# Two GpSimd additions go between its decay products, VectorE copies one turned batch, chunk 0 has no state term

## The chip, the cores and the metric

One core of one Trainium2 chip runs the whole program. The metric is the device time of one execution in microseconds. Five engines work side by side, each on its own list of instructions in a fixed order, and they wait for each other at semaphores: TensorE (PE, its weight loads PEld), VectorE (DVE), ScalarE (ACT), GpSimd (POOL) and SyncE (SP), which here only starts DMAs. GpSimd works on SBUF; matmul results are in PSUM.

## The reference

The input x has 16 images of 64 channels by 32 x 32, in fp32. Two blocks are added to it one behind the other:

```
x = x + DCT2(group_norm(x))            # 32 groups of 2 channels, 32x32 cosine transform in both directions
x = x + mixer(group_norm(x))

mixer(u):                              # u as 1024 tokens of 64 channels
    z0, x0, z, xBC, dt = u @ in_proj_w.T
    dt  = softplus(dt + dt_bias)                       # 4 heads
    xs, Bm, Cm = silu(causal_conv4(xBC))               # 64 + 32 + 32 channels
    # for every head, token by token:
    h_t = h_(t-1) * exp(dt_t * A) + dt_t * xs_t (x) Bm_t
    y_t = h_t . Cm_t + D * xs_t
    y   = rms_norm(y * silu(z)) * norm_w
    out = concat(silu(z0) * x0, y) @ out_proj_w.T
    s   = sigmoid(relu(mean(out) @ se_w1 + b1) @ se_w2 + b2)
    return out * s
```

The state h starts at zero, so in the first chunk of tokens no state comes in from before it.

## The kernel before

**Tiling.** Two images stand together on the 128 partitions (2 x 64 channels), so there are 8 pairs, n = 0 to 7. The 1024 tokens of an image are 8 chunks of 128. The recurrence is computed by chunks: within a chunk as a product of a 128 x 128 matrix (Cm against Bm, `cbs`, times the decays between two tokens and for four heads, `gmat`) with x (`xdt`), and between chunks by a state that is carried (`st`), read through Cm and multiplied by the decay since the chunk's beginning (`e_ch`).

**The order.** Nothing is scheduled by a planner. Each engine has a hand-written list, a function `step(n, p)` that is issued for n = 0 to 6, and a list of its own for the last pair. Step n does the second half of pair n (convolution, chunks, output) and, in between, the first block and the projections of pair m = n + 1, with its gates (dt) near the end of the step.

**One step as the chain sees it.** TensorE: convolution of pair n (`project_xbc`, lines 913 and 914), transposes of both batches (`turn`, line 935: batch 0 into PSUM tile `bb`, batch 1 into `fa`), `cb` for batch 0 (line 949), the first transform of pair m (`dct1`, line 872, into `fa`), `cb` for batch 1, the chunk states (line 961), the output product of the pair before (1049, 1050), `decay_to(n, 0)` (line 988), decay differences `diff` (line 1009), the second transform (line 878), `decay_to(n, 1)`, `state_y` (line 975), and then the main part: 16 units v = 2 * chunk + batch. In it, TensorE makes the difference of the log decays, ScalarE its exp (line 751), and the product with `cbs` is made by VectorE (line 557), or for v = 3, 7, 11 and 15 by GpSimd (line 351); TensorE multiplies the result with `xdt` (line 1035). Interleaved with it are the norm of pair m (lines 857, 858, 402, 404, GpSimd's power of line 311, 409), ScalarE's u (line 694), the shift of u by DMA into `uu` (lines 244 to 247), and the projections (886, 895, 898).

**The end of a step.** VectorE turns dt (line 456) and runs the gates: g_v (458), g_na (462), then ScalarE's g_e (699), g_w (468), ScalarE's g_lw (703), and five more small instructions to g_a (488). ScalarE, in order, loads the table for silu (line 810) and applies it to z0 (line 713), which frees half a PSUM tile; then TensorE projects z into `fa` (line 903), its second half once VectorE has made `mlp` (line 507). VectorE's `gated_y` adds `td` to the chunk results (567). `td` is D * xs (ScalarE, line 757), and GpSimd adds to it the state's part, `e_ch`, in `direct_add(n, s)`, line 345, for either half s. In GpSimd's step these two additions are last:

```
main(n, 3)
main(n, 7)
norm(n + 1, 1)
main(n, 11)
main(n, 15)
direct_add(n, 0)
direct_add(n, 1)
```

In its list for the last pair they already stand between `main(7)` and `main(11)`.

**The turned batches.** ScalarE copies both from PSUM into `xbt` (line 730), with one semaphore, `xbt_ready`. VectorE multiplies them by g_dx (`x_decayed`, 520 and 524), GpSimd by g_dt (`x_dt`, line 336). GpSimd's `decay` copies part of `ex` into `st_dec` (line 324).

**Chunk 0.** `state_y` reads a tile of zeros, `st_none`, in place of a state for chunk 0; the exp (line 743) and the product (line 544) run over all columns of the half.

Of the kernel before, what the change touches and what calls it, by code (L numbers as in the profile page):

```python
# [86 lines left out]
def build(nc, x, const, weight, lrows, rrows, hrows, out):  # L87
# [3 lines left out]
    with ExitStack() as ctx:  # L91
# [49 lines left out]
        xd2 = sb("xd2", [P, 2, CHUNKS, CH])  # L141
        st_dec = sb("st_dec", [P, CH, LINKS])
        st = sb("st", [P, CH, LINKS])
        st_none = sb("st_none", [P, CH])
        cbs = sb("cbs", [P, 2, CHUNKS, CHUNK])

        gmat = [sb(f"gmat{i}", [P, HEADS, CHUNK]) for i in range(GMATS)]
# [30 lines left out]
        def by_head(t):  # L178
# [11 lines left out]
        zx_done, z0_ready, mlp_ready, z_done, z_ready, dt_done, dtv_ready, xbc_done, xbc_ready = (  # L190
            sem(n) for n in ("zx_done", "z0_ready", "mlp_ready", "z_done", "z_ready", "dt_done", "dtv_ready",
                             "xbc_done", "xbc_ready"))
        dtt_ready = sem("dtt_ready")
        ct_loaded = [sem(f"ct_loaded{b}") for b in range(2)]
        gate_step, gate_exp, gate_ready = sem("gate_step"), sem("gate_exp"), sem("gate_ready")
        gsum_done, ex_ready, part_step, part_ready, drows_loaded = (
# [101 lines left out]
        @block.gpsimd  # L298
        def _(pool):
            nc.gpsimd.memset(rms_eps[:, :], RMS_EPS)  # L300
            nc.gpsimd.memset(mhalf[:, :], -0.5).then_inc(res_free[0], 16)
            nc.gpsimd.memset(st_dec[:, :, :], 0.0).then_inc(res_free[1], 16)
            nc.gpsimd.memset(st_none[:, :], 0.0)
            nc.gpsimd.memset(st[:, :, :], 0.0)
            nc.gpsimd.memset(uu[:, :, :], 0.0).then_inc(zeroed, 1)
            pool.wait_ge(zeroed, 1)

            def norm(m, g):

                pool.wait_ge(var_ready, 2 * m + g + 1)  # L310
                nc.gpsimd.tensor_tensor(gs[g][:, 2:3], gs[g][:, 1:2], mhalf[:, 0:1], ALU.pow).then_inc(rstd_ready, 1)  # L311

            def residual(m, p):
                pool.wait_ge(dct_ready, m + 1)
                x1_new = x1[m % 3]
                nc.gpsimd.tensor_tensor(x1_new[:, :], x_in[p][:, :], x1_new[:, :], ALU.add).then_inc(x1_ready, 1)  # L316

            def decay(n):

                summed = n + 1  # L320
                pool.wait_ge(weight_loaded, 16)
                pool.wait_ge(ex_ready, summed)
                v = ex[0:STROWS, GCOLS:GCOLS + HEADS * CHUNKS].rearrange("p (h k) -> p h k", h=HEADS)
                nc.gpsimd.tensor_copy(  # L324
                    st_dec[0:STROWS, :, 1:LINKS].rearrange("p (h c) k -> p h c k", h=HEADS),
                    v[:, :, 1:LINKS].unsqueeze(2).to_broadcast([STROWS, HEADS, HDIM, LINKS - 1]))\
                    .then_inc(dec_ready, 1)

            def x_dt(n):

                pool.wait_ge(gate_ready, n + 1)
                for b in range(2):
                    pool.wait_ge(xd2_ready, 2 * n + b + 1)
                    for odd in range(2):
                        at = odd * (2 * HDIM + HDIM)
                        nc.gpsimd.tensor_tensor(xdt[:, b, :, :, at:at + HDIM], turned_x(b)[:, :, odd::2, :],  # L336
                                                per_head(g_dt[:, :], b)[:, :, odd::2, :], ALU.mult)\
                            .then_inc(xdt_ready, 1)

            def direct_add(n, s):  # L340

                cols = slice(s * HALF, (s + 1) * HALF)
                pool.wait_ge(xd_ready, 2 * n + 2)
                pool.wait_ge(t1_ready, 2 * n + s + 1)
                nc.gpsimd.tensor_tensor(td[:, cols], td[:, cols], e_ch[:, cols], ALU.add).then_inc(td_ready, 1)

            def main(n, v):

                i, b = divmod(v, 2)
                pool.wait_ge(l_ready, UNITS * n + v + 1)  # L350
                nc.gpsimd.tensor_tensor(gmat[v % GMATS][:, :, :], gmat[v % GMATS][:, :, :],  # L351
                                        cbs[:, b, i, :].unsqueeze(1).to_broadcast([P, HEADS, CHUNK]), ALU.mult)\
                    .then_inc(gp_ready, 1)

            def step(n, p):
                norm(n + 1, 0)
                decay(n)
                x_dt(n)
                residual(n + 1, 1 - p)
                main(n, 3)  # L360
                main(n, 7)
                norm(n + 1, 1)
                main(n, 11)
                main(n, 15)
                direct_add(n, 0)
                direct_add(n, 1)

            norm(0, 0)
            for b in range(2):
                nc.gpsimd.memset(ct[b][:, :], 0.0)  # L370
            nc.gpsimd.memset(xdt[:, :, :, :, :], 0.0).then_inc(zeroed, 1)
            pool.wait_ge(zeroed, 2)
            residual(0, 0)
            norm(0, 1)
            step(0, 0)
            for n in range(1, PAIRS - 1):
                step(n, n % 2)
            decay(PAIRS - 1)
            x_dt(PAIRS - 1)
            main(PAIRS - 1, 3)  # L380
            main(PAIRS - 1, 7)
            direct_add(PAIRS - 1, 0)
            direct_add(PAIRS - 1, 1)
            main(PAIRS - 1, 11)
            main(PAIRS - 1, 15)

        @block.vector
        def _(dve):
# [116 lines left out]
            def gated_mlp(m, p, s):  # L505
                dve.wait_ge(z0_ready, 2 * m + s + 1)
                nc.vector.tensor_tensor(mlp[p][:, s * HALF:(s + 1) * HALF], z0s[:, s * HALF:(s + 1) * HALF],
                                        (fa, bb)[s][:, 1, :], ALU.mult).then_inc(mlp_ready, 1)

            def cb(n):  # L510

                for s in range(2):
                    dve.wait_ge(cb_done, 4 * n + s + 1)
                    nc.vector.tensor_copy(cbs[:, 0, 4 * s:4 * s + 4, :].rearrange("p k i -> p (k i)"), bb[:, s, :])\  # L514
                        .then_inc(cbs0_ready, 1)

            def x_decayed(m):

                dve.wait_ge(ex_ready, m + 1)
                nc.vector.tensor_tensor(g_dx[:, :], g_dt[:, :], ex[:, 0:GCOLS], ALU.mult).then_inc(w_ready, 1)  # L520
                dve.wait_ge(w_ready, m + 1)
                for b in range(2):
                    dve.wait_ge(xbt_ready, 2 * m + b + 1)
                    nc.vector.tensor_tensor(by_head(xd2[:, b])[:, 0:LINKS], turned_x(b)[:, 0:LINKS],  # L524
                                            per_head(g_dx[:, :], b)[:, 0:LINKS], ALU.mult)\
                        .then_inc(xd2_ready, 1)
# [11 lines left out]
            def state_y(n):  # L538

                dve.wait_ge(e_ready, 2 * n + 2)  # L540
                for s in range(2):
                    cols = slice(s * HALF, (s + 1) * HALF)
                    dve.wait_ge(yi_done, 2 * n + s + 1)
                    nc.vector.tensor_tensor(e_ch[:, cols], ba[:, s, :], e_ch[:, cols], ALU.mult).then_inc(t1_ready, 1)

            def main(n, units):
                for v in units:
# [55 lines left out]
            def step(n, p, k):  # L603
# [4 lines left out]
                if later(n, 2):  # L608
                    out_gated(n - 2, p, k - 1)
                dct1(m)  # L610
                cb(n)
                x_decayed(n)
                dct2(m)
# [46 lines left out]
                step(n, n % 2, n // 2)  # L660
            step(PAIRS - 2, 0, PAIRS // 2 - 1)
            out_gated(PAIRS - 3, 1, PAIRS // 2 - 2)
            cb(PAIRS - 1)
            x_decayed(PAIRS - 1)
            y_norm(PAIRS - 2, 0)
# [13 lines left out]
        def _(act):  # L679
# [45 lines left out]
                                         bias=W[f"convb{b}"]).then_inc(xbc_ready, 1)  # L725

            def turn(m):
                for b in range(2):
                    act.wait_ge(xt_done, 2 * m + b + 1)
                    nc.scalar.activation(xbt[b][:, :, :].rearrange("p (a k) c -> p a (k c)", a=2),  # L730
                                         (bb, fa)[b][:, :, :], ACT.Copy).then_inc(xbt_ready, 1)

            def cb(n):

# [5 lines left out]
            def decay_exp(n, s):  # L740

                act.wait_ge(e_done, 2 * n + s + 1)
                nc.scalar.activation(e_ch[:, s * HALF:(s + 1) * HALF], bsm[:, :], ACT.Exp).then_inc(e_ready, 1)

            def main(n, units):
                for v in units:
# [104 lines left out]
        def _(pe):  # L851
# [15 lines left out]

            def dct1(m):
                pe.wait_ge(wt_ready, m + 1)
                pe.wait_ge(xbt_ready, 2 * m)  # L870
                for s in range(2):
                    last = mm(fa[:, s, :], C["dct"], wt[:, s * HALF:(s + 1) * HALF], start=True, stop=True)  # L872
                last.then_inc(dct1_done, 1)
# [65 lines left out]
            def cb(n, b):  # L939

                for s in range(2):
                    pe.wait_ge(ct_loaded[b], 16 * n + 16)
                    if b == 0:
                        pe.wait_ge(xbt_ready, 2 * n + 1)
                    else:
                        pe.wait_ge(cbs0_ready, 2 * n + s + 1)
                    for j in range(CHUNKS // 2):
# [17 lines left out]
            def state_y(n):  # L965
# [2 lines left out]
                if later(n):  # L968
                    pe.wait_ge(o_ready, 2 * n)
                for s in range(2):  # L970
                    for j in range(CHUNKS // 2):
                        i = s * CHUNKS // 2 + j
                        entering = st_none[:, :] if i == 0 else st[:, :, i - 1]
                        for b in range(2):
                            last = mm(ba[b * CH:(b + 1) * CH, s, j * CHUNK:(j + 1) * CHUNK], entering,  # L975
                                      ct[b][:, i * CHUNK:(i + 1) * CHUNK], start=True, stop=True)
                    last.then_inc(yi_done, 1)

            def decay_to(n, s):
# [3 lines left out]
                    pe.wait_ge(st_ready, n + 1)  # L983
                else:
                    pe.wait_ge(e_ready, 2 * n + 1)
                for b in range(2):
                    v = b * CHUNKS + s * CHUNKS // 2
                    last = mm(bsm[b * CH:(b + 1) * CH, :], head_rows[:, :],
                              lrow[0][:, v:v + CHUNKS // 2, :].rearrange("p k j -> p (k j)"), start=True, stop=True)
                last.then_inc(e_done, 1)  # L990

            def diff(n, v):
# [250 lines left out]
```

## Time and profile before

| what | value |
|---|---|
| median of 3 runs | 425.99 us (423.5, 425.99, 428.57) |
| the profiled execution | 424.42 us |
| its span, first to last instruction | 422.5 us |
| busy share of TensorE, VectorE, ScalarE, GpSimd | 85%, 65%, 59%, 30% |
| share of the chain that ended last | PE 62%, DVE 15%, ACT 15%, issue 4%, DMA 2%, POOL 1% |
| line 903 on the chain, two steps in a row | starts at 174.23 and 220.65 us |
| mean granted clock of TensorE | 0.972 of full |

A row of the chain of waits has the start in us, the duration in us, and engine, tile and line; "issue" is time in which nothing that the profile shows was waited for. A row of the timeline has start and duration in us, engine and line, operation, the tile written and those read, shapes, a count where several alike are merged, and in brackets how long the engine sat idle before and who released it. A row about a line's instructions has the count and the shortest, median and longest duration in ns, and the first and last start in us. Starts and ends of adjoining matmuls overlap in the timeline, since their ends are modelled.

### The profile page before, as it was taken

How to read it: one execution, taken by the hardware profiler on the slowest of the kernel's cores; microseconds unless marked ns; L12 is line 12 of the kernel's file. 1: busy time of each engine (PE TensorE's matmuls, PEld its weight loads, DVE VectorE, ACT ScalarE, POOL GpSimd, SP SyncE). 2: the span in 40 equal slices, each digit the busy share in tenths (PEclk: the TensorE clock that was granted, in tenths of full speed). 3: DMA queues.
4: the chain of work that ended last, by engine and by line, in shares of the span. 5: the costliest groups of instructions: out<-in, count | busy, mean ns of one | idle time of the engine just before them, and what ended most of it. 6: DMA issues, size and time to landing. Idle time of an engine off the chain costs nothing.

```text
span 422.5 us, 7226 instructions
## 1 busy us (share of the span) xinstructions
PE 357.4 (85%) x2784; PEld 206.1 (49%) x2784; DVE 274.6 (65%) x520; ACT 247.8 (59%) x402; POOL 126.6 (30%) x125
## 2 busy tenths in 40 slices
PE   0439987899899998899889998899889989996753
PEld 0114664456544754466544754366545654473421
DVE  1434467956777757955887757865796678652742
ACT  1104747566755957576756775675756675575352
POOL 2320036303450235203540335013630345031320
PEclk9977999999999999999999999999999999999688
DMA  8925100601051101411060203211040204020101
GB/s 280 180 69 149 28 13 2 151 12 28 0 129 36 47 31 33 118 31 60 2 150 14 76 2 82 69 35 55 2 102 17 73 1 101 14 73 4 51 0 50
DMA packets 23664, 25.04 MB, mean 59 GB/s; under 512 B 18768, under 2 KB 18768, under 8 KB 23632
## 3 DMA queue, kind: packets, MB, share of 16 engines
q1 hardware_dynamic: 23632, 24.60, 22.2%
q8 instruction: 22, 0.36, 0.4%
q14 instruction: 10, 0.08, 0.1%
HBM read 8.74 MB, written 4.19 MB: 31 GB/s over the span
## 4 chain that ended last, share of the span: by engine, by line
PE 62%; DVE 15%; ACT 15%; issue 4%; DMA 2%; POOL 1%; SPq 0%; DVEq 0%; ACTq 0%; POOLq 0%
PE bb L949 7%; PE fa L913 7%; PE fa L914 7%; DVE gmat L557 4%; PE ba L1049 4%; PE fa L872 4%; PE fa L878 4%; PE fa L903 4%; PE ba L1043 4%; PE ba L1050 3%; PE ba L975 3%; PE bsm L961 2%; DVE stats L392 2%; ACT u L694 2%; ACT gmat L751 2%
## 5 line engine op out<-in xcount | busy, mean ns | idle before, releaser
L557 DVE TENSOR_TENSOR gmat<-bb,cbs 128x512 f32<-128x512 f32 x64 | 42.1, 681 | 37.1 <-ACT bb L751 37.0
L351 POOL TENSOR_TENSOR gmat<-gmat,cbs 128x512 f32<-128x512 f32 x32 | 40.7, 1270 | 38.7 <-ACT gmat L751 38.7
L1035 PE MATMUL ba<-gmat,xdt 128*32 128x128 f32 x1024 | 40.9, 284 | 5.4 <-POOL gmat L351 5.4
L751 ACT ACTIVATE bb<-bb 128x512 f32<-128x512 f32 x64 | 35.0, 575 | 12.2 <-PE bb L1009 12.2
L311 POOL TENSOR_TENSOR gs<-gs,mhalf 128x1 f32<-128x1 f32 x16 | 8.8, 548 | 104.7 <-DVE gs L404 104.7
L316 POOL TENSOR_TENSOR x<-x_in,x 128x1024 f32<-128x1024 f32 x8 | 18.9, 2366 | 60.6 <-DVE x L447 60.6
L1035 PEld LDWEIGHTS ba<-gmat,xdt 128*32 128x32 f32 x1024 | 25.4, 111 | 22.6 <-issue 22.5
L1009 PE MATMUL bb<-rrow,lrow 128*128 128x256 bf16 x128 | 23.0, 285 | 13.6 <-DVE gmat L557 13.0
L913 PE MATMUL fa<-uu,conv_w 128*128 128x512 f32 x64 | 34.1, 614 | 0.0
L949 PEld LDWEIGHTS bb<-ct,xbc 128*128 128x128 f32 x256 | 30.4, 192 | 6.8 <-issue 6.7
L949 PE MATMUL bb<-ct,xbc 128*128 128x128 f32 x256 | 31.8, 277 | 1.7 <-ACT xbt L730 1.7
L914 PE MATMUL fa<-uu,conv_w 128*128 128x512 f32 x64 | 32.6, 591 | 0.0
L724 ACT ACTIVATE xbc<-fa,wgt 128x512 f32<-128x512 f32 x32 | 21.9, 683 | 15.9 <-PE fa L914 15.8
L336 POOL TENSOR_TENSOR xdt<-xbt,g_dt 128x256 f32<-128x256 f32 x32 | 28.4, 916 | 7.1 <-DVE xd L524 7.1
L514 DVE COPY cbs<-bb 128x512 f32<-128x512 f32 x16 | 11.1, 692 | 23.9 <-PE bb L949 23.9
L776 ACT ACTIVATE o<-ba 128x512 f32<-128x512 f32 x16 | 9.6, 597 | 28.3 <-PE ba L1050 28.3
L751 ACT ACTIVATE bsm<-bsm 128x512 f32<-128x512 f32 x32 | 18.4, 576 | 10.2 <-PE bsm L1009 10.2
L324 POOL COPY st_dec<-ex 96x384 f32<-96x384 f32 x8 | 4.0, 501 | 67.9 <-ACT ex L708 67.9
L903 PE MATMUL fa<-u,wgt 128*128 128x512 f32 x32 | 15.8, 615 | 9.3 <-ACT z0s L713 9.3
L557 DVE TENSOR_TENSOR gmat<-bsm,cbs 128x512 f32<-128x512 f32 x32 | 21.9, 684 | 1.3 <-ACT bsm L751 1.1
L694 ACT ACTIVATE u<-x,gs 128x1024 f32<-128x1024 f32 x8 | 9.9, 1241 | 18.8 <-DVE gs L409 18.8
L872 PE MATMUL fa<-wt,cst 128*128 128x512 f32 x32 | 17.0, 656 | 4.6 <-DVE wt L433 4.6
(134 smaller groups left out, 774.7 us busy)
## 6 DMA issues: line engine op xcount, KB each, us to landing
uu<-u SPq DMA_DIRECT2D x32, 256.0 KB, 4.3
x_in<-in_x SPq DMA_DIRECT2D x8, 512.0 KB, 5.5
out<-res SPq DMA_DIRECT2D x8, 512.0 KB, 2.7
rrow<-in_rrows SPq DMA_DIRECT2D x4, 512.0 KB, 8.5
ct<-xbc SPq DMA_DIRECT2D x16, 128.0 KB, 2.3
lrow<-in_lrows SPq DMA_DIRECT2D x2, 512.0 KB, 10.0
wgt<-in_weight SPq DMA_DIRECT2D x1, 867.0 KB, 6.8
lrow<-part SPq DMA_DIRECT2D x48, 16.0 KB
```

The lines of the kernel that those rows point to most:

```text
L336: nc.gpsimd.tensor_tensor(xdt[:, b, :, :, at:at + HDIM], turned_x(b)[:, :, odd::2, :], per_head(g_dt[:, :], b)[:, :, odd::2, :], ALU.mult)\
L351: nc.gpsimd.tensor_tensor(gmat[v % GMATS][:, :, :], gmat[v % GMATS][:, :, :], cbs[:, b, i, :].unsqueeze(1).to_broadcast([P, HEADS, CHUNK]) ...
L557: nc.vector.tensor_tensor(gmat[v % GMATS][:, :, :], diff_banks[v % 4].rearrange("p (h i) -> p h i", h=HEADS), cbs[:, b, i, :].unsqueeze(1) ...
L724: nc.scalar.activation(xbc[b][:, s * HALF:(s + 1) * HALF], fa[:, s, :], ACT.Silu, bias=W[f"convb{b}"]).then_inc(xbc_ready, 1)
L751: nc.scalar.activation(decays, diff_banks[v % 4], ACT.Exp).then_inc(l_ready, 1)
L872: last = mm(fa[:, s, :], C["dct"], wt[:, s * HALF:(s + 1) * HALF], start=True, stop=True)
L903: mm(fa[:, s, :], W["z"], u[:, s * HALF:(s + 1) * HALF], start=True, stop=True).then_inc(z_done, 1)
L913: mm(fa[:, s, :], conv_w[:, b, 0, :], uu[:, b, s * HALF + 2:s * HALF + 2 + HALF], start=True, stop=False)
L914: mm(fa[:, s, :], conv_w[:, b, 1, :], uu[:, b, s * HALF:s * HALF + HALF], start=False, stop=True)\
L949: last = mm(bb[:, s, j * CHUNK:(j + 1) * CHUNK], xbc[b][:, t], ct[b][:, t], start=True, stop=True)
L1009: last = mm(diff_v[:, :, cols], lrow[half][:, b * CHUNKS + i, :], rrow[:, :, b * CHUNKS + i, cols], start=True, stop=True)
L1035: last = mm(ba[r:r + 2 * HDIM, s, j * CHUNK:(j + 1) * CHUNK], xdt[:, b, i, pair, odd * 2 * HDIM:(odd + 1) * 2 * HDIM], gmat[(2 * i + b) % ...
```

## The change

GpSimd: in `step`, `direct_add(n, 0)` moves behind `main(n, 7)` and `direct_add(n, 1)` behind `main(n, 11)`. VectorE: a new `turn(m)`, behind `dct1(m)` in the step, copies batch 1 from `fa` into `xbt[1]` and increments a semaphore of its own, `xbt1_ready`; ScalarE copies batch 0 only. Waits for `xbt_ready` are recounted or go to the new semaphore. Chunk 0: its state matmuls are not issued, the exp, the matmul of `decay_to` and the product skip its 128 columns, and `e_ch` is zeroed there once at the start in place of `st_none`. The diff, without the lines that only declare:

```diff
-            nc.gpsimd.memset(st_none[:, :], 0.0)
+            nc.gpsimd.memset(e_ch[:, 0:CHUNK], 0.0)
...
                 main(n, 7)
+                direct_add(n, 0)
                 norm(n + 1, 1)
                 main(n, 11)
+                direct_add(n, 1)
                 main(n, 15)
-                direct_add(n, 0)
-                direct_add(n, 1)
...
+            def turn(m):
+
+                dve.wait_ge(xt_done, 2 * m + 2)
+                nc.vector.tensor_copy(xbt[1][:, :, :].rearrange("p k c -> p (k c)"),
+                                      fa[:, :, :].rearrange("p a f -> p (a f)")).then_inc(xbt1_ready, 1)
...
-                    dve.wait_ge(xbt_ready, 2 * m + b + 1)
+                    dve.wait_ge((xbt_ready, xbt1_ready)[b], m + 1)
...
                 for s in range(2):
-                    cols = slice(s * HALF, (s + 1) * HALF)
+                    skip = (1 - s) * CHUNK
+                    cols = slice(s * HALF + skip, (s + 1) * HALF)
                     dve.wait_ge(yi_done, 2 * n + s + 1)
-                    nc.vector.tensor_tensor(e_ch[:, cols], ba[:, s, :], e_ch[:, cols], ALU.mult).then_inc(t1_ready, 1)
+                    nc.vector.tensor_tensor(e_ch[:, cols], ba[:, s, skip:], e_ch[:, cols], ALU.mult)\
+                        .then_inc(t1_ready, 1)
...
                 dct1(m)
+                turn(n)
                 cb(n)
...
             def turn(m):
-                for b in range(2):
-                    act.wait_ge(xt_done, 2 * m + b + 1)
-                    nc.scalar.activation(xbt[b][:, :, :].rearrange("p (a k) c -> p a (k c)", a=2),
-                                         (bb, fa)[b][:, :, :], ACT.Copy).then_inc(xbt_ready, 1)
+                act.wait_ge(xt_done, 2 * m + 1)
+                nc.scalar.activation(xbt[0][:, :, :].rearrange("p (a k) c -> p a (k c)", a=2),
+                                     bb[:, :, :], ACT.Copy).then_inc(xbt_ready, 1)
...
                 act.wait_ge(e_done, 2 * n + s + 1)
-                nc.scalar.activation(e_ch[:, s * HALF:(s + 1) * HALF], bsm[:, :], ACT.Exp).then_inc(e_ready, 1)
+                skip = (1 - s) * CHUNK
+                nc.scalar.activation(e_ch[:, s * HALF + skip:(s + 1) * HALF], bsm[:, skip:], ACT.Exp)\
+                    .then_inc(e_ready, 1)
...
                 pe.wait_ge(wt_ready, m + 1)
-                pe.wait_ge(xbt_ready, 2 * m)
+                pe.wait_ge(xbt1_ready, m)
...
                 for s in range(2):
-                    for j in range(CHUNKS // 2):
+                    for j in range(1 - s, CHUNKS // 2):
                         i = s * CHUNKS // 2 + j
-                        entering = st_none[:, :] if i == 0 else st[:, :, i - 1]
                         for b in range(2):
-                            last = mm(ba[b * CH:(b + 1) * CH, s, j * CHUNK:(j + 1) * CHUNK], entering,
+                            last = mm(ba[b * CH:(b + 1) * CH, s, j * CHUNK:(j + 1) * CHUNK], st[:, :, i - 1],
                                       ct[b][:, i * CHUNK:(i + 1) * CHUNK], start=True, stop=True)
...
+                skip = 1 - s
                 for b in range(2):
                     v = b * CHUNKS + s * CHUNKS // 2
-                    last = mm(bsm[b * CH:(b + 1) * CH, :], head_rows[:, :],
-                              lrow[0][:, v:v + CHUNKS // 2, :].rearrange("p k j -> p (k j)"), start=True, stop=True)
+                    last = mm(bsm[b * CH:(b + 1) * CH, skip * CHUNK:], head_rows[:, :],
+                              lrow[0][:, v + skip:v + CHUNKS // 2, :].rearrange("p k j -> p (k j)"),
+                              start=True, stop=True)
```

## Rows read from the trace of the kernel before

**Rows 1.** Chain of waits, end of step 4: start us, duration us, what.

```profile
215.38 0.61 DVE g_v L458
...
216.01 1.21 DVE g_na L462
...
217.53 0.88 DVE g_w L468
...
220.00 0.61 ACT z0s L713
...
223.28 1.06 PE fa L913 x2
```

**Rows 2.** Instructions of three gate lines: shortest/median/longest ns, first and last start.

```profile
L458 DVE TENSOR_TENSOR g_v<-dt_turned,wgt x8: 261/597/601, 34.2 to 354.7; 128x64 f32<-128x64 f32 x8
...
L462 DVE SCALAR_TENSOR_TENSOR g_na<-g_v x8: 226/1198/1201, 34.5 to 355.3; 128x64 f32<-128x64 f32 x8
...
L468 DVE TENSOR_SCALAR g_w<-g_e x8: 195/870/872, 35.0 to 356.8; 128x64 f32<-128x64 f32 x8
```

**Rows 3.** Timeline, GpSimd in the main part of step 4.

```profile
207.54 1.27 POOL L351 TENSOR_TENSOR gmat<-gmat,cbs 128x512 f32<-128x512 f32 x1 [0.78 <-ACT gmat L751]
...
210.56 0.55 POOL L311 TENSOR_TENSOR gs<-gs,mhalf 128x1 f32<-128x1 f32 x1 [1.76 <-DVE gs L404]
...
211.47 1.28 POOL L351 TENSOR_TENSOR gmat<-gmat,cbs 128x512 f32<-128x512 f32 x1 [0.36 <-ACT gmat L751]
...
214.62 1.27 POOL L351 TENSOR_TENSOR gmat<-gmat,cbs 128x512 f32<-128x512 f32 x1 [1.87 <-ACT gmat L751]
...
215.85 2.50 POOL L345 TENSOR_TENSOR td<-td,e_ch 128x512 f32<-128x512 f32 x2
```

**Rows 4.** Timeline, last shift of u and two projections, step 4.

```profile
215.68 0.60 SPq L247 DMA_DIRECT2D uu<-u  x1
...
218.31 1.02 PE L898 MATMUL bb<-u,wgt 128*128 128x512 f32 x2
...
220.65 1.98 PE L903 MATMUL fa<-u,wgt 128*128 128x512 f32 x4 [1.32 <-ACT z0s L713]
```

**Rows 5.** Chain of waits, TensorE behind the output product, step 4.

```profile
198.81 0.34 PE bsm L988 x2
...
199.69 1.72 PE fa L878 x4
...
201.74 1.89 PE ba L975 x31
```

**Rows 6.** DMAs of line 247, the last of the four shifts of u.

```profile
DMA to landing us min/median/max: 3.7/5.2/6.3
```

**Rows 7.** Durations (as rows 2): additions, VectorE's products in one tile, GpSimd's products xdt.

```profile
L345 POOL TENSOR_TENSOR td<-td,e_ch x16: 1263/1270/1276, 76.6 to 399.2; 128x512 f32<-128x512 f32 x16
...
L557 DVE TENSOR_TENSOR gmat<-bb,cbs x64: 636/682/693, 61.0 to 403.9; 128x512 f32<-128x512 f32 x64
...
L336 POOL TENSOR_TENSOR xdt<-xbt,g_dt x32: 637/897/1172, 55.0 to 380.3; 128x256 f32<-128x256 f32 x32
```

**Rows 8.** Timeline, the turned batches and what follows, step 4.

```profile
186.86 1.09 PE L935 MATMUL fa<-cst,xbc 128*128 128x128 f32 x8
...
187.99 1.02 ACT L730 ACTIVATE xbt<-fa 128x1024 f32<-128x1024 f32 x1
...
189.33 0.69 DVE L514 COPY cbs<-bb 128x512 f32<-128x512 f32 x1 [2.04 <-PE bb L949]
...
190.02 1.88 PE L872 MATMUL fa<-wt,cst 128*128 128x512 f32 x4
```

**Rows 9.** Timeline, the last pair: g_dx and the state products.

```profile
376.09 0.46 DVE L520 TENSOR_TENSOR g_dx<-g_dt,ex 128x64 f32<-128x64 f32 x1
...
377.85 1.53 PE L961 MATMUL bsm<-xd,xbt 128*32 128x64 f32 x28 [0.40 <-issue]
```

**Rows 10.** Timeline, ScalarE's exp of the third decay difference, step 4.

```profile
204.00 0.58 ACT L751 ACTIVATE bsm<-bsm 128x512 f32<-128x512 f32 x1 [0.44 <-PE bsm L1009]
```

More of the change, by code:

```diff
@@ L143, in build @@
         st = sb("st", [P, CH, LINKS])
-        st_none = sb("st_none", [P, CH])
         cbs = sb("cbs", [P, 2, CHUNKS, CHUNK])
@@ L192, in build @@
                              "xbc_done", "xbc_ready"))
-        dtt_ready = sem("dtt_ready")
+        dtt_ready, xbt1_ready = sem("dtt_ready"), sem("xbt1_ready")
         ct_loaded = [sem(f"ct_loaded{b}") for b in range(2)]
@@ L662, in _ @@
             out_gated(PAIRS - 3, 1, PAIRS // 2 - 2)
+            turn(PAIRS - 1)
             cb(PAIRS - 1)
@@ L943, in cb @@
                     if b == 0:
-                        pe.wait_ge(xbt_ready, 2 * n + 1)
+                        pe.wait_ge(xbt_ready, n + 1)
                     else:
```

## The prediction, made before the changed kernel ran

> **What bounds the kernel now.** I read the table of busy shares first: TensorE leads with 85%, but no engine is busy throughout, so shares don't say which wait counts. The chain of waits does. One part of each repetition is not TensorE work: behind the last products of a pair the chain runs through single small steps of VectorE and ScalarE (g_v, g_na, g_w, a table load behind it, z0s), and only then does TensorE go on with the z projection of line 903 and the convolution of line 913 [rows 1]. From there to the end of the state products TensorE is nearly unbroken.
>
> Second, the durations of those small steps. They have 64 elements a partition, and each has one odd instruction among its eight: g_v lasts 261 ns once and 597 ns otherwise, g_na 226 and 1198, g_w 195 and 870 [rows 2]. The fast one of each is the first (34 to 35 us), ahead of step 0, where GpSimd has nothing to do. In a loop step GpSimd runs its fourth decay product from 214.62 for 1.27 us and then its two additions from 215.85 for 2.50 us [rows 3]. g_v (215.38, 0.61) ends at 215.99, 0.10 behind the product's end at 215.89; g_na (216.01, 1.21) ends at 217.22, just behind the end of the first addition at about 217.1; g_w (217.53, 0.88) ends at 218.41, 0.06 behind the second's end at 218.35 [rows 1, 3]. So these VectorE instructions read and write SBUF only, and each is held until the GpSimd instruction beside it has ended. By the Trainium skill, page "GPSIMD Engine Reference", section "Key points", GpSimd shares its SBUF interfaces with VectorE and contends with VectorE instructions in a 2-port mode or with two SBUF inputs; by that rule, the trace agrees, since g_v and g_na have two SBUF inputs and g_w is fp32 from SBUF to SBUF with one.
>
> **Part 1: the additions move.** In steps 0 to 6 one addition now stands behind the second GpSimd product, ahead of the power of the norm, and the other behind the third product. In the last step the order was already like that and stays. Their data (t1 and xd of the same step) is finished ahead of the second product, so both start as the queue lets them.
>
> What comes free: g_na goes from 1.20 to 0.23 us (0.97) and g_w from 0.87 to 0.20 (0.67), 1.65 us together [rows 2]. g_v stays at 0.60, as the fourth product keeps its place. z0s, which starts at 220.00 and lasts 0.60, then ends at 218.95 instead of 220.60 [rows 1]. What is late next is TensorE itself: its pair of line 898 starts at 218.31 [rows 4], and such a pair takes the queue 0.86 (0.43 a matmul, four of line 878 in 1.72 [rows 5]), so the queue reaches line 903 at 219.17. That start moves from 220.65 to 219.17: 1.48 us. The low bound is the idle time that the trace puts ahead of line 903, 1.32 [rows 4]; the high one is 1.65.
>
> Line 903's four matmuls take 1.98 us where four back to back cost 1.72 (0.43 each); the 0.26 between is the second half's wait for VectorE's gated product mlp, which follows z0s. With z0s 1.65 earlier and TensorE only 1.48, that product ends by about 219.7 and is wanted at 219.17 + 0.86 = 220.03, so I take the 0.26 too. Part 1: 1.48 + 0.26 = 1.74 us a step, between 1.32 and 1.91. Next, the convolution's matmuls start at 223.28 less 1.74 = 221.54 [rows 1]. They need the shifted copies of u; the last of these is issued at 215.68 [rows 4] and lands 5.2 us later at the median, 220.9, which still is in time, but at the longest, 6.3 us, it is 222.0 [rows 6].
>
> What it costs at the new places. The second product starts at 207.54 and lasts 1.27 [rows 3], so the first addition ends at 208.81 + 1.27 = 210.08, and the power behind it starts at 210.56 today, when VectorE releases it: 0.48 us of cover, the power being queued behind the addition and ScalarE's u behind the power. The second addition runs between the third product (211.47 and 1.28, so 212.75) and the fourth, which starts at 214.62: 1.27 us of work in 1.87. Beside the additions now stand VectorE's decay products. They have one operand in PSUM, and 64 of them lie between 636 and 693 ns, although a GpSimd product runs beside many of them [rows 7]. The additions themselves vary only from 1263 to 1276 ns [rows 7]. I cost the new places at nothing; if the 0.48 is overrun, the excess goes to every step.
>
> **Part 2: VectorE copies the second turned batch.** A copy of 128x512 from PSUM takes 0.69 us [rows 8]; one of 128x1024 costs between that and twice that, 1.38. As most of it is columns it is nearest the upper end, and I take 1.3. It can start when TensorE's second eight transposes are done (186.86 + 1.09 = 187.95). VectorE is then free: it waits 2.04 us until 189.33 for the first product of cb [rows 8]. So the copy ends at about 189.28, inside that wait, and TensorE's first transform, which now waits for it, starts at 190.02 [rows 8]. Cost 0; by the upper end it ends at 189.36 and pushes cb's first copy by 0.03 us, a copy that TensorE waits for only behind the transform, so still nothing. Without that cover a copy would cost its length. ScalarE loses 1.02 us of work, its table load and ex come that much earlier, but VectorE takes ex up only behind its second cb copy, so in the loop that yields nothing.
>
> GpSimd's copy into st_dec follows ex, and moves off the g_dx of VectorE, which at 0.46 us is longer than a free 64-element product. In the last step TensorE waits 0.40 us for what follows g_dx [rows 9]: against the 226 ns of a free g_na about 0.23 us, once.
>
> **Part 3: chunk 0 without a state term.** It takes away 4 of 32 matmul records of line 975, 1.89 us for 31, so 0.061 each: 0.24. The first pair of line 988 goes from 512 to 384 columns: at most a quarter of 0.34, 0.085 [rows 5]. ScalarE's exp and VectorE's product on chunk 0 shrink by a quarter of a 128x512 piece too (0.15 each, by the 0.58 of a decay exp [rows 10]). TensorE is in one piece from the state products to the third decay difference, and ScalarE, idle for 0.44 before it takes that difference at 204.00, can follow [rows 10]. I take 0.30 a step, between 0 (swallowed by a GpSimd product behind the residual addition) and 0.35. In the last step the shortened exp and product lie on the chain as well: with g_dx and its own 0.30 I take 0.5 us in all beyond the loop, rather low.
>
> **The sum.** Seven steps by 1.74 + 0.30 = 14.3 us, and 0.5 at the end: 14.8. The profiled execution took 424.42 us, span 422.5 and 1.9 around it: 409.6. The median of the three runs, 425.99, is 1.57 above it (they lie between 423.5 and 428.57), so against the median the forecast is 411.2 us, 3.5% less.
>
> **Rivals.** (a) The shifted copies of u land too late for the earlier convolution: at their longest landing 0.44 us a step comes back, 3.1 us, 414.3. For it: TensorE's demand comes 1.74 nearer. Against it: the median landing leaves 0.6. Chance 0.08.
>
> (b) The long g_na and g_w are not GpSimd's doing but come from the steps' own dependencies. Then only part 3 and the end remain, 2.6 us: 423.4, no change that can be told. Against it stand three pairs of equal end times and the three fast first instances. Chance 0.04.
>
> (c) The hold moves along: the additions hold the decay products beside them to their end, about 1 us at each place, and 14.8 less 7 x 2 is nothing: 425.2. Against it is the maximum of 693 ns. VectorE's decay products have one SBUF input only, and by the rule of that page of the Trainium skill they don't contend; the trace agrees for the products of GpSimd, no run here shows it for its additions. Chance 0.04.
>
> (d) Slower: an addition stretches itself when VectorE works beside it, as GpSimd's xdt products do (637 ns at best, 1172 at worst [rows 7]), and the power of the norm queues behind it. The cover is 0.48 and the gain of a step 2.04, so it decides at an addition of 1.27 + 0.48 + 2.04 = 3.8 us. At 4.2 us the power is 0.4 late beyond the gain, and the second addition delays the fourth product and so g_v by about as much: 7 x 0.8 = 5.6 us, 431.6. The stretch of xdt, 1.84 times, would make the addition 2.3 us, which costs 0.55 a step and gives 415. Chance of slower 0.03, of the mild form 0.05.
>
> The forecast itself keeps 0.76. The range goes from 407.5 (the high ends 1.91 and 0.35, 16.3 us in all, and the runs' own spread) to 417 (part 1 at 1.32, part 3 at 0, which gives 9.7 us and 416.3), and takes in (a) and the mild (d). About 1% is what a measurement of this kernel can tell from no change; faster by more: 0.89, within it 0.08, slower 0.03.
>
> **What would show it.** In the profile after: g_na about 0.23 and g_w about 0.20 us in every step, g_v unchanged; no idle time of TensorE ahead of line 903; each repetition of the loop about 2.0 us shorter; GpSimd's power of the second norm still starting right behind its release; the new VectorE copy at about 1.3 us inside the wait for cb; 28 records of the state product a step. I am wrong if g_na and g_w stay long, if the decay products or the additions grow, or if the convolution begins to wait for the copies of u.

## The result, and the profile after

The changed kernel takes 409.74 us in the median of 4 runs (408.92 to 410.45); the kernel before has 424.75 us in the median of 4 (422.31 to 428.57). The ratio is 0.966, with a 95% interval of 0.962 to 0.970. The profiled execution took 410.45 us, its span 408.7 instead of 422.5: 13.8 us less, where 14.8 were forecast.

The chain of waits from the end of the fourth pass of the loop to the end of the fifth, to be held against [rows 1] and [rows 5], whose "step 4" is the fourth pass, n = 3 (start us, duration us, what; line 913 is now the z projection, 984 the state product, 761 the decay exp):

```profile
213.15 1.72 PE fa L913 x4
...
240.34 1.66 PE ba L984 x27
...
242.37 0.58 ACT bsm L761
...
255.78 1.06 PE bb L905 x2
256.84 0.86 PE bb L908 x2
257.70 1.72 PE fa L913 x4
```

g_v, g_na, g_w, the table load and z0s have left the chain. TensorE goes from line 908 to line 913 without a gap, and its share of the chain went from 62% to 75%. The state product has 27 records there in 1.66 us (28 in the timeline), where it had 31 in 1.89. Two starts of the z projection in a row are 257.70 - 213.15 = 44.55 us apart, where they were 46.42: 1.87 us a step. This distance ("the loop" below) is the measure for all that follows. From the second z projection of a profile on it is the same from pass to pass to 0.02 us, with one exception that is told with the third addition; the first pass is 3 to 4 us shorter in every profile. Whole runs of one kernel differ by more than 1%.

The three gate lines, as in [rows 2] (count, shortest/median/longest ns, first and last start):

```profile
L457 DVE TENSOR_TENSOR g_v<-dt_turned,wgt x8: 261/596/603, 34.0 to 342.8; 128x64 f32<-128x64 f32 x8
...
L461 DVE SCALAR_TENSOR_TENSOR g_na<-g_v x8: 224/225/226, 34.3 to 343.5; 128x64 f32<-128x64 f32 x8
...
L467 DVE TENSOR_SCALAR g_w<-g_e x8: 194/195/195, 34.8 to 344.0; 128x64 f32<-128x64 f32 x8
```

g_na and g_w are short in all eight pairs; g_v is as it was. The timeline of the fifth pass shows GpSimd at its new places, and what follows them, as [rows 3] and [rows 4] did:

```profile
247.13 1.27 POOL L344 TENSOR_TENSOR td<-td,e_ch 128x512 f32<-128x512 f32 x1
...
248.94 0.55 POOL L310 TENSOR_TENSOR gs<-gs,mhalf 128x1 f32<-128x1 f32 x1 [0.53 <-DVE gs L403]
...
251.09 1.28 POOL L344 TENSOR_TENSOR td<-td,e_ch 128x512 f32<-128x512 f32 x1
...
252.99 1.26 POOL L350 TENSOR_TENSOR gmat<-gmat,cbs 128x512 f32<-128x512 f32 x1 [0.63 <-ACT gmat L761]
...
256.72 0.60 ACT L722 ACTIVATE z0s<-fa 128x512 f32<-128x512 f32 x1
...
257.37 0.36 PEld L913 LDWEIGHTS fa<-u,wgt 128*128 128x128 f32 x2 [0.50 <-ACT z0s L722]
257.53 1.88 PE L913 MATMUL fa<-u,wgt 128*128 128x512 f32 x4
```

Both additions end before what is queued behind them is released: GpSimd is idle for 0.53 us ahead of the power and 0.63 us ahead of the fourth product. z0s ends at 257.32. TensorE's weight load for line 913 still waits for it, but its products don't: they start at 257.53, right behind those of line 908. So z0s has about 0.2 us of room left and no more.

### The profile page after: what moved, and what is told of

Read it like the earlier page. It is cut to its first block, busy times and chain, and to the rows that moved or that the text cites. A ratio compares the mean times of both kernels' runs of the same rounds, so it can differ in the third digit from the quotient of the medians.

```text
span 408.7 us, 7162 instructions
## 1 busy us (share of the span) xinstructions
PE 353.4 (86%) x2752; PEld 205.3 (50%) x2752; DVE 269.5 (66%) x528; ACT 240.4 (59%) x394; POOL 126.7 (31%) x125
## 4 chain that ended last, share of the span: by engine, by line
PE 75%; DVE 10%; ACT 7%; issue 3%; POOL 2%; DMA 2%; SPq 0%; DVEq 0%; POOLq 0%
PE bb L959 7%; PE fa L923 7%; PE fa L924 7%; PE ba L1046 6%; PE ba L1060 4%; PE fa L882 4%; PE fa L888 4%; PE ba L1054 4%; DVE gmat L564 4%; PE ba L1061 3%; PE fa L913 3%; PE ba L984 3%; PE bb L1020 3%; PE bsm L971 3%; DVE stats L391 2%
## 5 line engine op out<-in xcount | busy, mean ns | idle before, releaser
L335 POOL TENSOR_TENSOR xdt<-xbt,g_dt 128x256 f32<-128x256 f32 x32 | 28.4, 915 | 13.1 <-DVE xd L529 13.1
L344 POOL TENSOR_TENSOR td<-td,e_ch 128x512 f32<-128x512 f32 x16 | 20.4, 1276 | 0.0
L1020 PEld LDWEIGHTS bb<-rrow,lrow 128*128 128x128 bf16 x128 | 8.9, 99 | 22.7 <-DVE gmat L564 19.1
```

What stands on the lines that cost most here:

```text
L1020: last = mm(diff_v[:, :, cols], lrow[half][:, b * CHUNKS + i, :], rrow[:, :, b * CHUNKS + i, cols], start=True, stop=True)
```

## The experiments

My theory: a VectorE instruction without an operand in PSUM is held until the GpSimd instruction beside it has ended; the two additions did that to g_na and g_w, ahead of ScalarE's table load, and this is 1.6 of the 1.9 us a step. Rivals: it is the relief of ScalarE, or TensorE's shorter work, or that the additions come early enough for `gated_y`.

**Each part alone.** The first run has only the new order on GpSimd:

```diff
                 main(n, 7)
+                direct_add(n, 0)
                 norm(n + 1, 1)
                 main(n, 11)
+                direct_add(n, 1)
                 main(n, 15)
-                direct_add(n, 0)
-                direct_add(n, 1)
```

> The kernel before with the new order of GpSimd's additions alone. My theory (VectorE's SBUF-only gate steps are held by the additions): g_na 0.23 and g_w 0.20 us in every step, 1.59 us a step (1.49 at the start of line 903, 0.10 inside it), 7 x 1.59 = 11.1 us, span about 411.4, ratio to before 0.974. The rival (the gain comes from ScalarE's relief or from TensorE's shorter work in step): g_na stays at 1.2 us or the ratio stays above 0.99.

Measured: 415.13 us, ratio 0.981 (0.976 to 0.985), span 412.2. Its chain of waits:

```profile
169.63 1.72 PE fa L903 x4
...
214.47 1.72 PE fa L903 x4
```

44.84 us, 1.58 less than before. The last z projection starts 359.93 - 348.98 = 10.95 us earlier than in the kernel before, where 11.1 were expected. The ratio is above the 0.974 I gave, which lies just outside the interval: from the last z projection to the end this profiled execution took 412.2 - 348.98 = 63.2 us, that of the kernel before 422.5 - 359.93 = 62.6 (the section on what was not expected comes back to this).

The second has only VectorE's copy: the new `turn` on VectorE behind `dct1`, ScalarE's for batch 0 alone, and the recounted waits, as in the diff above.

> The kernel before with VectorE's copy of the second turned batch alone. My theory: the 1.22 us copy lies inside the wait for the first product of cb, and only the last pair gains (g_dx free of GpSimd's copy, 0.25 us): span 422.2, ratio 1.00. The rival (ScalarE's relief is what counts) expects 1 us a step, ratio 0.982; one who sees the copy on the path expects 1.003 or more.

Measured: ratio 1.001 (0.997 to 1.005). Two starts of the z projection are 220.92 - 174.50 = 46.42 us apart, unchanged. The relief of ScalarE is worth nothing in the loop, and the copy costs nothing. Where the copy lies shows best in the timeline of the changed kernel, as [rows 8]:

```profile
226.65 1.22 DVE L512 COPY xbt<-fa 128x1024 f32<-128x1024 f32 x1 [0.70 <-PE fa L945]
...
227.98 0.69 DVE L519 COPY cbs<-bb 128x512 f32<-128x512 f32 x1
...
228.68 1.88 PE L882 MATMUL fa<-wt,cst 128*128 128x512 f32 x4
...
229.49 0.22 DVE L525 TENSOR_TENSOR g_dx<-g_dt,ex 128x64 f32<-128x64 f32 x1
```

It ends at 227.87, 0.11 before the first copy of `cbs` and 0.81 before the transform that waits for it. g_dx is down from 0.46 to 0.22 us, since GpSimd's copy into `st_dec` now runs ahead of it. In the last pair that counts: in both profiles with the copy TensorE's wait of 0.40 [rows 9] is 0.15, here in the changed kernel:

```profile
364.20 1.53 PE L971 MATMUL bsm<-xd,xbt 128*32 128x64 f32 x28 [0.15 <-issue]
```

The third leaves out chunk 0's state term alone (the hunks of `decay_exp`, `decay_to` and both `state_y`).

> The kernel before with chunk 0's state term left out alone. My theory: 0.28 us a step of TensorE, on the chain in all 8, and 0.25 us more in the last pair: 2.5 us, span 420.0, ratio 0.994. The rival (swallowed by GpSimd's third-unit product, which waits for the residual addition): under 1 us, ratio 0.998 or more.

Measured: 421.96 us, ratio 0.996 (0.993 to 0.999), span 420.1. The loop is 264.44 - 218.31 = 46.13 us, 0.29 less than before. So the parts add up: 1.58 + 0.00 + 0.29 = 1.87, what the changed kernel has. The rival by which a GpSimd product swallows it falls. That the span is nearly the 420.0 expected is luck in part: up to the first z projection this execution was 39.08 - 37.92 = 1.2 us shorter than the one before, and behind the last one 0.8 us longer.

**Is it the place in the queue or the collision?** Here the additions stay last in GpSimd's step of the kernel before and start even later:

```diff
                 main(n, 15)
+                pool.wait_ge(gate_ready, n + 2)
                 direct_add(n, 0)
                 direct_add(n, 1)
```

> The kernel before; the two additions stay last in GpSimd's step, but wait for the last gate step of the next pair (gate_ready), so that they run behind g_v to g_a. My theory (only the collision counts, not the place in the queue): g_na 0.23, g_w 0.20, a product of the gated y or two delayed by up to 1.3 us with room behind them; span 411.5 to 412.5, ratio 0.974 to 0.977. The rival (the additions have to be early because gated_y waits for them) expects most of the gain gone, ratio 0.99 or more.

Measured: 414.52 us, ratio 0.979 (0.974 to 0.984), span 411.1; the loop is 256.22 - 211.39 = 44.83 us, as with the new order. The span is a little under the range I gave and the ratio a little over it; this execution was 39.08 - 35.99 = 3.1 us shorter ahead of the first z projection and 2.6 us longer behind the last than that of the kernel before, so its span says less than the loop. Timeline, end of the fourth pass:

```profile
210.87 2.49 POOL L345 TENSOR_TENSOR td<-td,e_ch 128x512 f32<-128x512 f32 x2 [2.92 <-DVE g_a L489]
211.04 0.69 DVE L508 TENSOR_TENSOR mlp<-z0s,fa 128x512 f32<-128x512 f32 x1 [0.24 <-ACT z0s L714]
...
212.25 0.69 DVE L568 TENSOR_TENSOR td<-td,ba 128x512 f32<-128x512 f32 x1 [0.52 <-POOL td L345]
...
212.97 0.95 DVE L571 TENSOR_TENSOR yg<-td,zs 128x512 f32<-128x512 f32 x1
```

The additions now make VectorE wait 0.52 us for td, and hold yg (0.95 instead of 0.69), a product of two SBUF tiles; mlp, with one operand in PSUM, runs beside them at 0.69. None of this is on the chain. To delay the additions is worth as much as to advance them, so their place in GpSimd's queue is not the cause, and the rival by which `gated_y` needs them early falls.

**One addition back.** In the changed kernel only `direct_add(n, 1)` goes behind `main(n, 15)` again.

> The changed kernel with only its second addition back behind the fourth product. My theory (a VectorE instruction without PSUM operands is held to the end of the GpSimd instruction beside it): g_v stays at 0.60, g_na is held by the one addition and goes from 0.23 to about 1.2 us, g_w stays at 0.20; z0s ends 0.95 later, 0.2 of which TensorE's own queue covers, and the second half of the z projection waits again, 0.1: the loop goes from 44.55 to about 45.4 us. A rival by which only two additions in a row hurt, or only their sum counts: half of 1.58, 45.3, but with both steps a bit longer.

Measured: 417.1 us, in a single execution; the loop is 216.79 - 171.32 = 45.47 us, 0.92 more than in the changed kernel. Timeline:

```profile
212.66 1.27 POOL L344 TENSOR_TENSOR td<-td,e_ch 128x512 f32<-128x512 f32 x1
...
212.82 1.20 DVE L461 SCALAR_TENSOR_TENSOR g_na<-g_v 128x64 f32<-128x64 f32 x1
...
214.34 0.20 DVE L467 TENSOR_SCALAR g_w<-g_e 128x64 f32<-128x64 f32 x1 [0.32 <-ACT g_e L708]
```

g_na, 0.23 us of work, ends at 214.02, 0.09 behind the addition's end at 213.93; g_w, with no GpSimd instruction beside it, is at 0.20. g_v stays at 0.60. Each is held by the one instruction that it meets. The loop alone would not tell this from the rival's 45.3; the durations do, since by the rival both steps would be somewhat longer.

**Which instructions are held.** Again the kernel before, the additions last, but waiting for g_w only (`gate_step` at 8n + 10), so that they run beside the rest of the gates.

> The kernel before, with the two additions last in GpSimd's step but waiting until g_w has been written, so that they run beside the gate steps that follow: g_t, the reciprocal, the second product, g_lp, g_dt and g_a, all without PSUM operands. My theory: g_na 0.23 and g_w 0.20, g_t (two SBUF inputs) and the reciprocal or its next step held to the ends of the two additions, and mlp, which stands behind them in VectorE's queue, late by about 1.3 us; z0s is on time, but the second half of the z projection waits: the loop between 45.6 and 46.3 us. The rival (only the steps ahead of ScalarE's table load matter): 44.8, as with the additions behind all gate steps.

Measured: 419.38 us, in a single execution; the loop is 217.52 - 171.76 = 45.76 us by the second half of the z projection, where the chain now has only that half. Timeline:

```profile
213.51 2.53 POOL L345 TENSOR_TENSOR td<-td,e_ch 128x512 f32<-128x512 f32 x2 [0.94 <-DVE g_w L469]
213.61 0.55 DVE L473 RECIPROCAL g_rw<-g_w 128x64 f32<-128x64 f32 x1
...
214.19 0.71 DVE L475 TENSOR_TENSOR g_t<-g_t,g_rw 128x64 f32<-128x64 f32 x1
214.94 1.19 DVE L481 TENSOR_TENSOR g_lp<-g_lw,g_t 128x64 f32<-128x64 f32 x1
...
216.79 0.68 DVE L508 TENSOR_TENSOR mlp<-z0s,fa 128x512 f32<-128x512 f32 x1
...
217.52 1.12 PE L904 MATMUL fa<-u,wgt 128*128 128x512 f32 x2 [0.66 <-DVE mlp L508]
```

The products with two SBUF inputs are held, 0.71 and 1.19 where they take 0.22 undisturbed; the second ends at 216.13, just behind the additions at 216.04. The reciprocal is not, although it reads and writes SBUF only: it lies wholly beside the first addition and takes 0.55 us, its 544 to 547 ns of the kernel before. Where I expected "g_t and the reciprocal or its next step", g_t had started ahead of the addition. mlp is late behind the held steps and TensorE waits 0.66 us, so the rival (only the steps ahead of the table load matter) falls.

**The cover of the power.** The changed kernel with one more addition of the same size, into a tile that nothing reads, ahead of the power of the second norm.

```diff
                 direct_add(n, 0)
+                nc.gpsimd.tensor_tensor(spare[:, :], xbt[0][:, 0:4, :].rearrange("p k c -> p (k c)"),
+                                        xbt[0][:, 4:8, :].rearrange("p k c -> p (k c)"), ALU.add)
                 norm(n + 1, 1)
```

> The changed kernel with one more GpSimd addition of the same size (two halves of xbt added into a spare tile, read by nothing) between the first moved addition and the power of the norm. My theory (the power is queued behind it, with 0.53 us of cover in the profile of the changed kernel): 1.28 - 0.53 = 0.75 us a step, the loop goes from 44.55 to 45.3 us. If instead the cover further down (TensorE's queue ahead of the z projection is bound by its own work) takes part of it, 0.2 to 0.6. The rival (GpSimd is off the path here): no change.

Measured: 414.94 us, in a single execution; the loop is 215.46 - 170.25 = 45.21 us, 0.66 more. Timeline:

```profile
250.68 1.27 POOL L363 TENSOR_TENSOR spare<-xbt 128x512 f32<-128x512 f32 x1
...
251.08 0.68 DVE L567 TENSOR_TENSOR gmat<-bb,cbs 128x512 f32<-128x512 f32 x1
...
251.91 0.54 POOL L311 TENSOR_TENSOR gs<-gs,mhalf 128x1 f32<-128x1 f32 x1
...
252.68 1.24 ACT L706 ACTIVATE u<-x,gs 128x1024 f32<-128x1024 f32 x1 [0.60 <-DVE gs L411]
```

The power is no longer released by VectorE, but by GpSimd itself, and ScalarE waits 0.60 us for what follows it. 0.09 of the 0.75 expected is lost in room further down. So GpSimd is close to the path at this place: the first moved addition was free, and a second one costs most of what exceeds the 0.53 us of cover. VectorE's decay product beside the addition stays at 0.68 us.

Two of this profile's passes were longer still, 46.72 us (from 123.53 to 170.25) and 46.80 us (from 260.66 to 307.46). The chain of waits in the first of them and in the pass behind it:

```profile
161.39 0.53 PE bb L1023 x2
161.91 1.01 PE ba L1049 x16
...
208.10 0.39 PE bb L1023 x2
208.49 0.57 PE ba L1049 x16
```

In both passes TensorE has just waited 1.1 us for the decay product behind the power. In the first its granted clock was then 0.50 of full from 162 to 164 us, that is 1.2 GHz, and the same products took nearly twice as long; in the second it stayed at 1.00, 2.4 GHz. In the other long pass the clock was 0.50 from 296 to 300 us. So behind the first pass the addition cost 0.66 us in four passes and 2.2 us in two. What decides between them stays open.

**A better last pair.** In the changed kernel the last pair has the longest gap of TensorE. VectorE waits for ScalarE's se_exp to write the output of pair 6 before it takes up the state product. The edit lets the state product and four decay products go first:

```diff
-            out(PAIRS - 2, 0, PAIRS // 2 - 1)
+            out_mean(PAIRS - 2)
+            out_relu(PAIRS - 2)
             state_y(PAIRS - 1)
-            main(PAIRS - 1, range(0, 10))
+            main(PAIRS - 1, range(0, 5))
+            out_gated(PAIRS - 2, 0, PAIRS // 2 - 1)
+            main(PAIRS - 1, range(5, 10))
```

> The changed kernel with another order on VectorE in the last pair: the gated output of pair 6 (1.7 us, it waits for ScalarE's se_exp) no longer ahead of the state product and the decay products, but behind the first four of these; mean and relu stay where they are. My theory: VectorE's product with the state starts at about 372 instead of 377.1 us, TensorE's 5.14 us of idle time ahead of the fifth decay difference shrinks to about 1, and its granted clock need not fall to 1.2 GHz behind it; 3 us in all, between 1 and 5: 406.7 us, ratio to before 0.958. The rival (the end is bound by the chain of GpSimd products and ScalarE's exps): under 1 us. The loop stays at 44.55.

Measured: 406.38 us (404.52 to 407.36), ratio 0.955 (0.951 to 0.959), faster than both kernels. VectorE's product with the state starts at 373.05 us. TensorE's wait for the first decay product in the timeline of the changed kernel:

```profile
378.93 1.20 PE L1020 MATMUL bb<-rrow,lrow 128*128 128x256 bf16 x4 [5.14 <-DVE gmat L564]
```

and in that of this one:

```profile
375.27 0.39 PE L1023 MATMUL bb<-rrow,lrow 128*128 128x256 bf16 x2 [0.54 <-DVE gmat L564]
```

From the last z projection to the end it is 405.5 - 347.74 = 57.8 us where the changed kernel has 408.7 - 346.80 = 61.9. The granted clock around these instructions (a row has the stretch and its length in us, the busy us, with counts, of TensorE, its weight loads, VectorE, ScalarE and GpSimd, the granted clock as a share of full speed, the DMAs' busy share and GB/s), first the changed kernel, then this one:

```profile
377.00:387.00 10.00, 8.07 (x92) 4.17 (x96) 6.97 (x12) 3.90 (x7) 3.73 (x3) 0.66 0.13 52
```

```profile
378.00:384.00 6.00, 3.79 (x62) 1.97 (x60) 5.18 (x8) 2.97 (x6) 4.04 (x3) 1.00 0.22 87
384.00:394.00 10.00, 6.59 (x56) 3.21 (x56) 3.87 (x6) 4.63 (x9) 2.53 (x2) 0.79 0.01 2
```

Behind the 5.14 us of idle time the clock fell to 1.2 GHz for part of the stretch, and four 256-column matmuls took 1.20 us where four of them take 0.61 at 370.51 us of this run; without the gap it stayed at 2.4 GHz there, and fell only later. A third part is the gated output itself: it took 1.72 us in the changed kernel, beside a GpSimd product, and takes 1.28 here, with no GpSimd instruction at its start. The 4.1 us go to all three, and the runs don't separate them.

## Why the prediction was right, and where it was not

The median of 409.74 us lies in the range, 1.5 us under the forecast of 411.2; against the kernel before, the forecast was 14.8 us and the profiled spans differ by 13.8. So the median is under the forecast although the gain is smaller: I had added 1.57 us for the distance of the earlier runs' median from the profiled one, and with 409.74 against 410.45 the changed kernel has no such distance. By the steps:

1. **The hold** was the right cause: additions elsewhere, early or late, give 1.58 us, one of the two back brings back one held step. Its wording was too wide. I said that the three steps read and write SBUF only and are held, and the reciprocal reads and writes SBUF only too and is not held. What the runs show as held has two SBUF inputs, or is g_w's tensor-scalar form. By the Trainium skill, page "GPSIMD Engine Reference", section "Key points", the contention is with a 2-port mode or two SBUF inputs; by that rule the trace agrees for all of them, if the reciprocal runs in no such mode, which no run here shows by itself.

2. **TensorE is late next, 1.48 us**: from ScalarE's third decay exp to the start of the z projection it was 220.65 - 204.00 = 16.65 us in the timeline, and is 257.53 - 242.37 = 15.16: 1.49.

3. **The 0.26 us inside the z projection** is the term that was mis-sized. It is 0.10: the four matmuls take 1.88 us in the timeline after, against 1.98 before [rows 4]. I had set the 1.98 against 1.72, but 1.72 was a piece of the chain, which begins where the matmul ahead of it ends, and the timeline's time contains 0.16 us of overlap at that seam. VectorE's mlp had kept TensorE waiting for 0.10 only. Over seven steps this is 1.1 of the 1.2 us by which the loop fell short (7 x 1.87 = 13.1 instead of 14.3).

4. **The new places cost nothing**: additions of 1269 to 1283 ns, where [rows 7] has 1263 to 1276, decay products at 635 to 693 ns, and the power still released by VectorE. The cover I read as 0.48 us is 0.53.

5. **VectorE's copy** lasts 1.22 us, taken as 1.3, and lies in the wait for `cb`.

6. **Chunk 0**: 0.29 us a step, taken as 0.30.

7. **The last pair**: 0.5 forecast, 62.6 - 61.9 = 0.7 found between the two profiles. Other executions differ there by up to 3 us (last section), so this confirms no size; only the 0.25 by g_dx is seen, twice.

8. **The rivals.** (a), copies of u too late: they land 4.9 to 6.3 us after their issue, the last of the fifth pass is issued at 252.85, so at the longest 259.15, and the convolution of that pair starts at 259.99 in the timeline without idle time. So the copies were in time even at their longest. I had put the longest landing beside one issue, 215.68, and that issue was the odd one of its profile: the issue ahead of it took 1.79 us where the other passes have about 0.6, and in the pass behind it the z projection starts 267.07 - 260.91 = 6.2 us behind the last issue, not 220.65 - 215.68 = 5.0. The run with the new order alone does have such a late issue, at 210.91, with the convolution at 216.76, 5.85 us behind it, and that pass takes 259.31 - 214.47 = 44.84 us like the others: the copy landed in time. (b) falls with the late additions, (c) with the unchanged decay products, (d) with the unchanged additions.

## What to carry to other kernels

Compare each small VectorE instruction's shortest duration with its median: where the long ones end with a GpSimd instruction, suspect a collision. Here it cost up to nearly the whole GpSimd instruction, 0.97 of 1.27 us, for 64 elements. To be sure, move the GpSimd instruction both ways, earlier and later. Put long GpSimd instructions beside VectorE work that has a PSUM operand (the decay products took 0.64 to 0.69 us here, with a GpSimd addition beside them or without) or beside its waits, not beside a latency chain of small SBUF steps, and look at what is queued behind them. When a start moves, compare times of one view only.

## What the runs showed that was not expected

The hold works the other way too. In the last pair of the changed kernel a GpSimd product stands first and VectorE's gated output, with two SBUF inputs, takes 1.72 us, where it takes 1.28 in the loop; in the run with the better last pair VectorE stands first, and the GpSimd product takes 1.57 us instead of 1.27:

```profile
374.87 1.26 POOL L350 TENSOR_TENSOR gmat<-gmat,cbs 128x512 f32<-128x512 f32 x1 [7.57 <-ACT gmat L761]
...
375.49 1.72 DVE L602 SCALAR_TENSOR_TENSOR res<-o,se,x 128x1024 f32<-128x1024 f32 x1
```

```profile
377.52 1.28 DVE L602 SCALAR_TENSOR_TENSOR res<-o,se,x 128x1024 f32<-128x1024 f32 x1
...
378.36 1.57 POOL L350 TENSOR_TENSOR gmat<-gmat,cbs 128x512 f32<-128x512 f32 x1 [1.29 <-ACT gmat L764]
```

GpSimd's own additions hardly stretch beside held steps (1261 to 1316 ns in the run with the additions behind g_w), and its xdt products, which run beside VectorE's products of 448 and 512 elements, do (637 to 1176 in the changed kernel).

The spread of whole runs lies outside the loop. Up to the first z projection the profiled executions took between 36.0 us (the late additions) and 39.8 us (the better last pair). From the last z projection to the end they took 62.6 us before, 61.9 in the changed kernel, 63.2 with the new order alone, 420.1 - 356.73 = 63.4 without chunk 0's term, 411.1 - 345.90 = 65.2 with the late additions and 425.2 - 360.20 = 65.0 with the copy alone, whose loop is no different from the kernel's before. In that part TensorE often waits, and its mean granted clock over the span was 0.972 and 0.971 in the first two, 0.960 and 0.965 in the last two. Of 34 executions of the kernel before that ran beside the experiments, the 18 at a granted clock of 0.972 have spans of 419.1 to 422.8 us, median 421.05, and the 16 at 0.956 to 0.966 have 423.2 to 426.9. The changed kernel had 0.971 in all four of its executions, with spans of 407.1 to 408.7. At like clocks the medians are thus 13.1 us apart, as much as the loop gives. That the rest of the 15.0 us between the two medians of the result comes from executions of the kernel before at a lower clock is likely, but not shown: their clocks are not known. What makes it fall longer in one execution than in another stays open.
